# Negated maxima through one DMA, and f's weights prepared within step 0, in a six-layer decoder kernel

### Which function is being tuned?

```
x = layernorm(x + L0_attn(x))            # layer a: norm, rotary q and k, Taylor softmax, 16 heads of 16
x = layernorm(x + L0_xattn(x, ctx))      # layer b: cross attention with masks, softmax = exp(s - max)
x = layernorm(x + L0_ffn(x))             # layer c: 8 experts 256 -> 512 -> 256, weighted by the top 2 of a gate
x = layernorm(x + L1_attn(x))            # layer d: delta rule, two FIR filters, gate
x = layernorm(x + L1_xattn(x, ctx))      # layer e: cross attention, softmax = exp(s - max)
x = layernorm(x + L1_ffn(x))             # layer f: FP4 feed-forward

def fp4_quant_dequant(x):                # blocks of 16 along the last axis
    scale = maximum(max(abs(xb)) / 6.0, 1e-12)
    return grid[searchsorted(mid, abs(xb / scale))] * sign(xb) * scale
def fp4_linear(x, w):  return fp4_quant_dequant(x) @ fp4_quant_dequant(w).T
gate = fp4_linear(x, w_gate); y = fp4_linear(x, w_up)      # 704 x 256 each
h = silu(gate) * y;           out = fp4_linear(h, w_down)  # 256 x 704
```

### Which lines change?

The three terms of the negated maxima go to a compact tile of 2 x 48 columns; two transposes turn it into one bank, ScalarE copies it to SBUF, and a DMA on SyncE's queue spreads its 48 rows over three partitions of q's turned tile. The raw weights of f get a place in the region that layer d uses from step 2 on. Their quantising and turning become a pseudo-layer w, active in step 0 alone, in banks 6 and 7; the other layers' weights are loaded behind the first x and ctx, and each layer waits for its own before its batch 0. The rotary angles are computed at a's segment a_rope. BODY has a new order of segments for all steps.

```diff
@@ -68,7 +68,7 @@
 
 
 
-LAG = {"a": 0, "b": 0, "c": 1, "d": 2, "e": 3, "f": 3}
+LAG = {"a": 0, "b": 0, "c": 1, "d": 2, "e": 3, "f": 3, "w": 0}
 
 
 def attention_segments(l, again):
...
@@ -97,22 +97,26 @@
 THREE = (["c_in", "c_gate", "c_comb"] + [f"c_{n}{e}{m}" for e in range(E) for n in ("up", "down") for m in "ab"]
          + ["c_res", "c_apply"])
 
+FOUR = [x for i in range(4) for x in (f"w_gu{i}", f"w_turn{i}")] + ["w_dn0", "w_dn1", "w_turn4", "w_scale"]
+
 
 
 BODY = """
-e_in e_part1 c_in e_part2 d_in c_gate e_turnq e_turnk d_proj c_comb e_max0 c_up0a e_max1 c_up0b e_max2 e_max3 c_down0a
-e_shift e_again d_conv e_score0 e_score1 e_weigh0 e_score2 d_silu e_weigh1 c_down0b e_score3 e_weigh2 e_weigh3 d_token
-e_out c_up1a c_up1b a_norm c_down1a e_res a_proj e_apply f_in a_rope c_down1b f_up0 a_part1 d_norm f_up1 a_part2
-c_up2a c_up2b d_chan c_down2a a_turnq f_round0 a_turnk d_gram c_down2b d_blocks c_up3a c_up3b c_down3a f_round1
-d_grams d_fir0 d_place d_fir1 f_down f_res f_apply a_score0 c_down3b a_score1 d_fir2 c_up4a a_weigh0 a_score2 d_fir3
-a_weigh1 a_score3 a_weigh2 a_weigh3 c_up4b a_out b_in c_down4a b_ctx d_one4 d_fir4 a_res d_two4 a_apply c_down4b
-c_up5a d_twb4 d_one5 b_x c_up5b d_fir5 d_two5 b_proj d_twb5 b_part1 c_down5a d_one6 d_fir6 d_two6 d_sums b_part2
-c_down5b d_scan0 b_turnq c_up6a d_scan1 c_up6b d_scan2 b_turnk c_down6a d_scan3 b_max0 c_down6b d_turn b_max1 d_gate
-d_gated b_max2 c_up7a b_max3 b_shift c_up7b d_logit c_down7a b_again d_weight c_down7b b_score0 d_mix b_score1
-b_weigh0 b_score2 b_weigh1 b_score3 b_weigh2 b_weigh3 d_ms d_out b_out c_res d_res c_apply d_apply b_res b_apply
+e_in e_part1 c_in e_part2 e_turnq d_in e_turnk c_gate d_proj e_max0 c_comb e_max1 c_up0a e_max2 c_up0b e_max3 e_shift
+c_down0a d_conv c_down0b e_again c_up1a e_score0 e_score1 e_weigh0 d_silu e_score2 e_weigh1 e_score3 e_weigh2 e_weigh3
+d_token e_out c_up1b c_down1a a_norm e_res c_down1b c_up2a c_up2b a_proj e_apply f_in a_rope c_down2a f_up0 d_norm
+a_part1 f_up1 a_part2 c_down2b d_chan c_up3a d_gram c_up3b c_down3a a_turnq d_blocks f_round0 c_down3b c_up4a c_up4b
+a_turnk c_down4a f_round1 d_grams f_down d_fir0 d_place d_fir1 w_gu0 w_turn0 w_gu1 f_res d_fir2 f_apply d_fir3
+a_score0 c_down4b a_score1 a_weigh0 a_score2 a_weigh1 a_score3 a_weigh2 a_weigh3 w_turn1 d_one4 d_fir4 w_gu2 a_out
+b_in d_two4 b_ctx a_res w_turn2 c_up5a d_twb4 a_apply d_one5 d_fir5 b_x c_up5b b_proj d_two5 b_part1 c_down5a d_twb5
+b_part2 b_turnq c_down5b b_turnk d_one6 d_fir6 d_two6 d_sums w_gu3 c_up6a d_scan0 c_up6b d_scan1 b_max0 c_down6a
+d_scan2 b_max1 d_scan3 b_max2 d_turn d_gate d_gated b_max3 b_shift c_down6b c_up7a d_logit b_again d_weight c_up7b
+w_turn3 d_mix b_score0 c_down7a w_dn0 w_dn1 b_score1 b_weigh0 b_score2 b_weigh1 b_score3 b_weigh2 d_ms b_weigh3 d_out
+b_out d_res d_apply b_res w_turn4 c_down7b c_res w_scale b_apply c_apply
 """.split()
 assert [n for n in BODY if n[0] in "efab"] == ONE
 assert [n for n in BODY if n[0] == "d"] == TWO and [n for n in BODY if n[0] == "c"] == THREE
+assert [n for n in BODY if n[0] == "w"] == FOUR
 for _first, _second in (("c_comb", "b_apply"), ("d_res", "c_apply"), ("e_res", "d_apply")):
     assert BODY.index(_first) < BODY.index(_second), _first
...
@@ -186,14 +190,11 @@
     def at(segment, *uses):
         u.extend((segment, use, bank) for use, bank in uses)
 
-    def turned(l, segment, use):
-        at(f"{l}_{segment}", *((f"{l}_{use}{i}", i) for i in range(4)))
-
     def attention(l, again):
         if again:
             for g in range(4):
                 at(f"{l}_max{g}", *((f"{l}_m{h}", h % 4) for h in range(4 * g, 4 * g + 4)))
-            turned(l, "again", "rT")
+            at(f"{l}_again", (f"{l}_rT", 0))
         for g in range(5):
             if g < 4:
                 at(f"{l}_score{g}", *((f"{l}_s{h}", h % 2) for h in range(4 * g, 4 * g + 4)))
...
@@ -342,6 +343,9 @@
                 s.os = (xTf, hf)
                 s.on = s.rest[:, :, 0:H, :].rearrange("p t h d -> p t (h d)")
                 s.rc = sb(f"rc_{g}", [P, T, H])
+                free = [s.rest[:, t, H:2 * H, :].rearrange("p h d -> p (h d)").bitcast(BF16) for t in range(T)]
+                s.mT = free[0][0:3 * H, 0:S]
+                s.m3 = free[1][:, 0:T * 3 * H].rearrange("p (t i h) -> p t i h", t=T, i=3)
 
         at_ = Attn("f")
         oTf = xTf
...
@@ -401,7 +405,8 @@
         f_hT = flat_pt[:, (T + 1) * FF:(T + 1) * FF + FCH * S].rearrange("p (c s) -> p c s", c=FCH)
         f_sc = flat_pt[:, (T + 1) * FF + FCH * S:(T + 1) * FF + FCH * S + 2 * (FF // BLK)].rearrange("p (a k) -> p a k", a=2)
 
-        raw_gu = flat_pt[:, 0:11 * D]
+        raw_gu = region[:, 2 * FF:2 * FF + 11 * D]
+        raw_sc = region[:, 2 * FF + 11 * D:2 * FF + 11 * D + 2 * (FF // BLK)].rearrange("p (a k) -> p a k", a=2)
         raw_dn = region[:, 8192:8192 + 2 * FF]
 
         scr = region[:, 6144:6144 + 128]
...
@@ -502,22 +514,23 @@
             mat(a_wv[:, :, :], "a_wv", s_wa)
             mat(a_wo[:, :, :], "a_wo", s_wa)
 
-            sp.dma_start(raw_gu.rearrange("p (a n) -> p a n", n=D),
-                         d["f_gu"].rearrange("(a p) n -> p a n", p=P)).then_inc(s_raw, 16)
-            sp.dma_start(raw_dn.rearrange("p (a n) -> p a n", n=FF),
-                         d["f_dn"].rearrange("(a p) n -> p a n", p=P)).then_inc(s_raw, 16)
-            for i, n in enumerate(("b_wq", "b_wk", "b_wv", "b_wo")):
-                mat(b_w[:, i], n, s_wb)
-            mat(c_wg[:, :, :], "c_wg", s_wc)
-            sp.dma_start(c_b2[:, :], d["c_b2"]).then_inc(s_wc, 16)
-            for i, n in enumerate(("d_wq", "d_wk", "d_wv", "d_wo")):
-                mat(d_w[:, i], n, s_wd)
-            mat(d_wb[:, :, :], "d_wb", s_wd)
-            mat(d_fg1[:, :, :], "d_fg1", s_wd)
-            mat(d_fg2[:, :, :], "d_fg2", s_wd)
-
             def at(t, b):
                 return t[bass.ds(b, 1)].rearrange("o (t p) n -> p (o t) n", p=P)
+
+            def other_weights():
+                sp.dma_start(raw_gu.rearrange("p (a n) -> p a n", n=D),
+                             d["f_gu"].rearrange("(a p) n -> p a n", p=P)).then_inc(s_raw, 16)
+                sp.dma_start(raw_dn.rearrange("p (a n) -> p a n", n=FF),
+                             d["f_dn"].rearrange("(a p) n -> p a n", p=P)).then_inc(s_raw, 16)
+                for i, n in enumerate(("b_wq", "b_wk", "b_wv", "b_wo")):
+                    mat(b_w[:, i], n, s_wb)
+                mat(c_wg[:, :, :], "c_wg", s_wc)
+                sp.dma_start(c_b2[:, :], d["c_b2"]).then_inc(s_wc, 16)
+                for i, n in enumerate(("d_wq", "d_wk", "d_wv", "d_wo")):
+                    mat(d_w[:, i], n, s_wd)
+                mat(d_wb[:, :, :], "d_wb", s_wd)
+                mat(d_fg1[:, :, :], "d_fg1", s_wd)
+                mat(d_fg2[:, :, :], "d_fg2", s_wd)
 
             def turn_heads(b, l, last, half):
...
@@ -538,16 +551,25 @@
                 yield f"{l}_turnk"
                 turn_heads(b, l, last, 1)
 
+            def max_rows(b, l):
+
+                sp.wait_ge(*PS.taken(f"{l}_rT", b))
+                sp.dma_start(at_.qT[MAX0:MAX0 + 3, :, :], at_.mT).then_inc(*att[l]["max_in"].up)
+
             def layer_a(b):
                 yield "a_norm"
                 sp.wait_ge(*xo["x2_ready"](b, 0))
                 sp.dma_start(x1[:, :, :], at(d["x"], b)).then_inc(*x_in.up)
                 sp.wait_ge(*xo["x3_ready"](b, 0))
                 sp.dma_start(ctxf[:, :, :], at(d["ctx"], b)).then_inc(*ctxf_in.up)
+                if b == 0:
+                    other_weights()
                 yield from turns(b, "a", ("e_s15", b - LAG["e"]))
 
             def layer_b(b):
                 yield from turns(b, "b", ("a_s15", b))
+                yield "b_again"
+                max_rows(b, "b")
 
             def layer_d(b):
                 yield "d_blocks"
...
@@ -755,9 +770,13 @@
                     mm.then_inc(*PS.full(use))
 
             def turn_again(b, l, a):
+                use = f"{l}_rT"
+                o = PS[use].bitcast(BF16)
                 pe.wait_ge(*att[l]["shift"](b))
-                for i in range(4):
-                    split_turn(b, l, a, SLOT, f"{l}_rT", 0, i)
+                pe.wait_ge(*PS.free(use, b))
+                for t in range(T):
+                    mm = pe.transpose(o[0:3 * H, t * P:(t + 1) * P], a.m3[:, t, :, :].rearrange("p i h -> p (i h)"), identb[:, :])
+                mm.then_inc(*PS.full(use))
 
             def score(b, l, a, h, rows_):
                 use = f"{l}_s{h}"
...
@@ -817,29 +836,7 @@
             for t in range(T):
                 mm = pe.transpose(bank_t[7][:, t * NB:(t + 1) * NB], vb[0:NB, 0, t * P:(t + 1) * P], ident[0:NB, 0:NB])
             mm.then_inc(s_setp, 1)
-            pe.wait_ge(s_setv, 3)
-            raw = raw_gu.rearrange("p (a n) -> p a n", n=D)
-            for a_ in range(11):
-                k = a_ % 2
-                if a_ >= 2:
-                    pe.wait_ge(s_seta, a_ - 1)
```

(197 more changed lines are left out.)

70 lines of the change are left out of this document (22 added, 48 removed).

### What does the profiler show before the change?

How to read it: one execution, slowest core, us unless ns; L and a number is a source line. 1 busy time by engine, 2 the same in 40 slices (tenths; PEclk the granted TensorE clock), 3 DMA queues, 4 the chain that set the end, 5 groups by cost and what they waited for, 6 DMA issues and landing times.

```text
span 3851.2 us, 52451 instructions
## 1 busy us (share of the span) xinstructions
PE 3140.6 (82%) x19460; PEld 2356.0 (61%) x19460; DVE 2442.1 (63%) x5735; ACT 1448.4 (38%) x2874; POOL 353.0 (9%) x710
## 2 busy tenths in 40 slices
PE   1577888989898988889898988989898988977554
PEld 0355666757575766757575766757575766756342
DVE  5224656676766757677666757676766766675743
ACT  1323343444434343443434343443434343432211
POOL 1000101010010101010010101010010101010100
PEclk9688989999999999999899989999999999998666
DMA  2232343332342333432332333422342333322010
GB/s 74 47 90 72 86 85 78 83 75 64 83 91 61 78 85 78 93 76 53 88 85 61 82 81 78 95 63 64 81 93 61 78 86 78 79 60 53 15 24 3
DMA packets 591192, 275.33 MB, mean 71 GB/s; under 512 B 464712, under 2 KB 553440, under 8 KB 590944
## 3 DMA queue, kind: packets, MB, share of 16 engines
q1 hardware_dynamic: 488544, 137.75, 19.0%
q10 hardware_dynamic: 102400, 134.23, 11.4%
HBM read 156.55 MB, written 14.68 MB: 44 GB/s over the span
## 4 chain that ended last, share of the span: by engine, by line
PE 56%; DVE 19%; ACT 11%; issue 6%; DMA 3%; SPq 3%; POOL 2%; PEldq 0%; DVEq 0%; PEld 0%; POOLq 0%; ACTq 0%
PE bank L709 20%; PE bank L930 7%; ACT pt_f L1191 5%; PE bank L786 5%; PE bank L766 3%; DVE nm_f L1574 2%; PE bank L753 2%; SPq L531 2%; DMA kT_f<-split_f 2%; PE bank L1091 2%; ACT split_f L1202 2%; PE bank L1012 2%; PE bank L718 2%; PE bank L1032 1%; PE bank L1023 1%
## 5 line engine op out<-in xcount | busy, mean ns | idle before, releaser
L930 PE MATMUL bank<-c_w,c_hb 128*128 128x256 f32 x2048 | 511.8, 392 | 6.6 <-PEq L1164 4.5
L709 PE MATMUL bank<-xTc,c_w 128*128 128x256 f32 x2048 | 501.1, 393 | 9.4 <-DVE yc L1718 6.6
L1191 ACT ACTIVATE pt_f<-bank 128x512 f32<-128x512 f32 x768 | 416.7, 595 | 238.7 <-PE bank L766 237.1
L1574 DVE TENSOR_REDUCE nm_f<-bank 128x2 f32<-128x512 f32 x512 | 315.4, 682 | 244.0 <-PE bank L753 240.9
L709 PEld LDWEIGHTS bank<-xTc,c_w 128*128 128x128 f32 x2048 | 390.2, 197 | 73.0 <-issue 10.8
L930 PEld LDWEIGHTS bank<-c_w,c_hb 128*128 128x128 f32 x2048 | 379.5, 195 | 71.9 <-issue 14.2
L1293 ACT ACTIVATE c_hb<-bank,cols 128x256 f32<-128x256 f32 x512 | 214.3, 470 | 554.9 <-PE bank L709 554.9
L1794 DVE SCALAR_TENSOR_TENSOR region<-vpad,cols,region 128x256 f32<-128x256 f32 x1024 | 414.5, 478 | 0.0
L766 PE MATMUL bank<-qT_f,kT_f 102*128 102x256 bf16 (+1 forms) x1536 | 285.7, 291 | 146.9 <-ACT pt_f L1191 97.1
L766 PEld LDWEIGHTS bank<-qT_f,kT_f 102*128 102x128 bf16 (+1 forms) x1536 | 109.3, 99 | 329.9 <-ACT pt_f L1191 229.0
L1191 ACT ACTIVATE xTf<-bank 128x512 f32<-128x512 f32 x112 | 66.8, 596 | 403.6 <-PE bank L718 375.3
(11 more groups left out here) (307 smaller groups left out, 5193.7 us busy)
## 6 DMA issues: line engine op xcount, KB each, us to landing
c_w<-in_c_w ACTq DMA_DIRECT2D x256, 512.0 KB, 4.7
gram_scratch<-region SPq DMA_DIRECT2D x32, 256.0 KB, 6.3
x<-in_x SPq DMA_DIRECT2D x16, 256.0 KB, 3.0
x<-in_ctx SPq DMA_DIRECT2D x16, 256.0 KB, 3.1
ctxb<-in_ctx SPq DMA_DIRECT2D x16, 256.0 KB, 3.0
out_dram<-x SPq DMA_DIRECT2D x16, 256.0 KB, 2.2
qT_f<-split_f SPq DMA_TRANSPOSE x192, 3.4
kT_f<-split_f SPq DMA_TRANSPOSE x192, 3.4
```

The costliest lines, as they stand in the source:

```text
L709: mm = pe.matmul(out_ap, l, r, start=(i == 0), stop=(i == len(pairs) - 1))
L930: mm = pe.matmul(PS[use][:, t * D:(t + 1) * D], c_hb[:, k, t * P:(t + 1) * P], c_w2[:, e % W_SLOTS, k, :], start=(k == 0), stop=(k == HC - 1))
L1191: act.activation(dst, PS[use].rearrange("p (c s) -> p c s", c=c), func, **kw).then_inc(*PS.drained(use))
L1574: dve.tensor_reduce(a.nm[:, :, h], PS[use].rearrange("p (t s) -> p t s", t=T), AX.X, ALU.max, negate=True)\
```

### How fast was the old version?

| | before |
|---|---|
| time, median of 3 (lowest to highest) | 3857.47 us (3849.73 to 3866.94) |
| profiled execution: time / span | 3852.97 us / 3851.2 us |
| TensorE matmul busy / weight loads | 3140.6 us (82%) / 2356.0 us (61%) |
| VectorE / ScalarE / GpSimd busy | 2442.1 (63%) / 1448.4 (38%) / 353.0 us (9%) |
| chain that ended last | PE 56%, DVE 19%, ACT 11%, issue 6%, DMA 3% |
| mean granted TensorE clock | 0.918 |
| busy tenths of TensorE in 40 slices | 1577888989898988889898988989898988977554 |

### What happened to the run time?

Faster: a run takes 2.8% less time than it did.

| | before | after |
|---|---|---|
| time, median | 3857.11 us | 3744.39 us |
| lowest to highest | 3849.73 to 3866.94 us | 3738.55 to 3768.26 us |
| ratio, 95% interval | | 0.9718 [0.9669, 0.9767] |
| mean granted TensorE clock | 0.918 | 0.906 |

A forecast was written before the change was run, and what follows sets the result against it. TensorE was taken as the engine nearly always busy in full steps. From 3857 us, 43 us for the start and 42 us for 32 places gave 3772 us; predicted 3770 us, range 3730 to 3812.

The forecast's parts named there:

- The start: Before layer a: first matmul from 87.12 to near 32 us, 55 us gained, less 12 us charged, net 43 us.
- The charge: In step 0: 12 us for table loads, shared copies and quantising pieces not beside transposing DMAs and exponentials.
- The time from the transposes to the rows in place: In b and e, every step: 3.5 us including the DMA's landing, only partly covered by matmuls placed in between.
- The rival in which it queues behind 512 KB loads and takes 7 us: Small DMA behind expert weights, order costing 3 us a step: each place loses 2.5 us, 3942 us; slower 0.03.
- The gain in each place: Second turn in b and e: 1.8 us gross, about 1.3 us net, in 32 places, 42 us.
- the new order at zero: All steps: the new order of segments was counted as bringing zero.
- That TensorE's saved time counts in full steps: Full steps: TensorE is nearly always busy, so its saving counts, 1.8 us gross, about 1.3 us net per place.

### Why was the prediction right, and where its sum was not?

The measured outcome, 3857 to 3744 us, has two causes. The work for f's weights left the front of the kernel: with that alone it took 3816 us, 40 us less. And every step got 4.2 us shorter, by the DMA and the new order together: with either of them alone the kernel took 3822 and 3837 us, no better than 3816; with both 3744. That is the main cause, 72 us: the DMA frees TensorE of 30 of 32 transposes in each of 32 places, some 54 us, but makes it wait some 3 us for the rows unless the order puts other matmuls there. The profile of the kernel with the start alone and that of the changed one, 69 us apart, split it: 54 us of transposes less, 15 us less of waiting at the turn (46.1 and 30.6 us), some 32 us less of other waits of TensorE, which the order closed, and some 31 us more for the other matmuls, at a mean granted clock of 0.906 for 0.915.

*The start: 55 us gained, because layer a no longer waits for VectorE's quantising, less 12 us charged for the pieces that don't fit into step 0; 43 us.* Right. The first matmul of layer a was forecast near 32 us and came at 30.92. It still waits for TensorE's own sequencer, which steps through the absent layers' counts. The charge was of the right size in the kernel with the start alone: 55.5 us ahead at the first instruction, 47.3 us at the first c norm, 39.5 us in the measured time. So most of the 40 us of quantising did fit into VectorE's idle time in step 0, where the profile before showed that engine busy for 54 of 180 us. What the charge was put down to, table loads and shared copies among it, wasn't measured apart.

*The time from the transposes to the rows in place, predicted 3.5 us.* Right: 3.25 us in b and 3.20 us in e, of which 2.5 us lie between the end of ScalarE's copy and the scores. The two transposes took 0.29 us and not 0.15, so the saving is 1.7 us gross in each place for 1.8. The rival in which it queues behind 512 KB loads and takes 7 us didn't happen; TensorE's waits for these rows had a longest of 2.9 us.

*The gain in each place, predicted as 1.3 us net in 32 places for the DMA, 42 us, with the new order at zero.* Here the sum failed, in its size and in its parts, and that the total still fell into the range is in part luck. By itself the DMA brought nothing, where 42 us were forecast: in the old order TensorE waited 62.6 us for the rows and 25.8 us for the maxima, 88.4 us at the turn for 46.1 us with the old path, and behind e's waits the granted clock was at 0.50 to 0.60 for 5 us, where with the old path it was at 0.68 to 1.00. In e, where nothing stood between the turn and the scores, the old path before the change looks like this (timeline; idle time before in brackets):

```profile
1646.74 1.99 PE L743 MATMUL bank<-identb,split_f 128*102 128x128 bf16 x32 [1.51 <-DVE split_f L1584]
1647.43 1.93 ACT L1212 COPY qT_f<-bank 102x1024 bf16<-102x1024 bf16 x2 [6.24 <-PE bank L743]
...
1648.77 0.69 DVE L1567 COPY qT_f<-bank 102x1024 bf16<-102x1024 bf16 x1 [0.20 <-PE bank L743]
...
1649.72 0.60 PE L766 MATMUL bank<-qT_f,kT_f 102*128 102x256 bf16 x4 [0.99 <-DVE qT_f L1567]
```

TensorE waits 1.51 us for the maxima's last term, transposes for 1.99 us, and waits 0.99 us more: 4.49 us in which it does nothing else. The same place in the changed kernel:

```profile
1578.24 7.17 DVE L1754 SCALAR_TENSOR_TENSOR region<-region,cols 128x256 f32<-128x256 f32 x18
...
1578.54 0.29 PE L778 MATMUL bank<-identb,rest_f 128*48 128x128 bf16 x2
...
1578.76 2.00 PE L733 MATMUL bank<-xTc,c_w 128*128 128x256 f32 x8
1578.87 0.36 ACT L1222 COPY rest_f<-bank 48x256 bf16<-48x256 bf16 x1 [3.71 <-PE bank L778]
1579.26 0.79 SPq L557 DMA_DIRECT2D qT_f<-rest_f  x1
...
1581.74 0.61 PE L785 MATMUL bank<-qT_f,kT_f 102*128 102x256 bf16 x4 [0.99 <-DMA qT_f<-rest_f]
```

There is no wait ahead of the transposes, since c's matmuls run until they are due, and 2.00 us of c's work stand inside the turn: from 1578.54 to 1581.74 only 1.20 us are not c's. That is 3.3 us won in e. In b, what isn't other work fell from 3.57 - 1.95 = 1.62 us to 3.25 - 1.99 - 1.04 = 0.22 us, 1.4 us won, near the 1.3 us forecast. The two make 4.7 us a step, 75 us in 16 steps. The term forecast at 42 us was too small because the order counted as nothing, though it supplies the work that covers the DMA, in e above all.

That 75 us come so near the 72 us measured is chance, since the other waits and the clock move by 30 us each, in opposite directions. Counted in the same way, the new order with the old turn and the convolution behind it should have won 49 us (2.87 us in e, 0.19 us in b), and the kernel was 17 us faster: TensorE's waits did fall by 51 us, but its busy time rose by 34 us with the same matmuls, at a mean clock of 0.902 for 0.915.

*Why the order alone made it slower.* In the changed kernel's rows d's convolution of 7.17 us starts on VectorE before the turn. With the old turn VectorE's copies of q queue behind it, TensorE idled 85.6 us in 16 steps, and the kernel took 3837 us. With the convolution moved behind the old turn it took 3799 us, and the same order with the DMA 3733 us. With the DMA, the place of the convolution made no difference clear of noise (3744 us ahead of the turn). So in the order with the convolution behind, the DMA path is worth 66 us. By the profiles, 74 us apart, it is TensorE's busy time that fell, from 3173.6 to 3101.7 us: 54 us of transposes, and 18 us of the other matmuls at a mean clock of 0.910 for 0.902. Its waits stayed at 566 and 564 us: those for the exponentials fell from 124.4 to 100.6 us, as ScalarE has one copy of 0.36 us in the turn where it had two of 1.0 us, and those at the turn rose from 11.1 to 30.4 us.

*That TensorE's saved time counts in full steps.* Half right. With 30 transposes added back in each place TensorE does 54 us more, and the kernel took 28 us more, with intervals that just touch. By the profiles TensorE was busy 40 us more and not 54, and waited 9 us less. Much of the rest came back in d's scan, where the granted clock was at 0.87 in three of six steps of the changed kernel and in one of six with the extra work. Why the clock differs there stays open.

*The DMA as a way of overlap.* The Trainium skill, page "DMA: Bandwidth & Descriptors", section "Rules for kernel authors", says to issue a DMA early, do compute, and wait for its semaphore late, so that its fixed cost is overlapped. This case's runs agree: in place of the old turn, the DMA was worth -5 us with nothing behind it in e, and 66 us in an order with c's matmuls there.

### What carries over to other kernels?

A path with a DMA in it replaces engine time by latency, so it pays only together with an order that puts ready work between its issue and its use; judge the two together, since each alone may show nothing or a loss. Ask also which engine the new path no longer needs: with VectorE out of the turn it didn't matter whether a 7 us block stood ahead of it, which with the old path stalled TensorE by 5.7 us a step. Don't take the waits that a change closes for its gain: read the busy time and the clock of the same instructions too, since here they gave back some 30 us. Set-up work for a layer that starts three steps later belongs in the idle time of the steps before it: of its 40 us only some 8 us showed by the first c norm.

### What did the runs show of the hardware?

- A small DMA within SBUF (48 rows of 512 bytes spread over three partitions, issued from SyncE's queue) had its data in use 2.5 to 2.6 us after the end of the engine copy that it waited for, in a kernel whose loads of 512 KB take 5.0 us to land (median). From the transposes ahead of the copy it was 3.15 to 3.25 us in every step of the middle.
- After 5.7 us of TensorE idle, a group of four bf16 matmuls took 1.01 us in place of 0.61 us, and the granted clock was 0.50, which is 1.2 of 2.4 GHz. With the DMA in the old order TensorE was idle for 1.25 us and then 2.9 us around two transposes, and the 5 us behind that were at 0.50 to 0.60 in each of ten steps. The idle time thus costs again in the work behind it. The Trainium skill, page "TensorE: Matmul & The Clock Gate", section "Part 1: The HAM clock gate (the "warmup" mystery)", says that the gate sets half or full rate by how busy TensorE has recently been; these rows agree.
- In d's scan the granted clock of a 40 us stretch was 0.87 in some steps and 1.00 in others of one and the same kernel, with TensorE 36.6 to 37.1 us busy in both. Part of a gain of a few us in a step can be given back there, so small changes to this kernel need their time measured, not summed.
- The same 18,436 matmuls outside the second turn took some 31 us more of TensorE's time in the changed kernel (mean granted clock 0.906) than in the kernel with the start alone (0.915), and some 36 us more with the DMA in the old order (0.903).
